# Moving the fetches of attention parts to one DMA queue in the output projection of a four-layer float32 kernel

## What was changed

- Part 2 is fetched at the end of the attention stage, behind parts 0 and 1, instead of behind the first seven loads of the weight ring.
- The fetches of parts 4 to 27 move from ScalarE's program to SyncE's. They stand behind the load of the weight block s + 7 of the same step, and wait as before for the last use of their buffer.
- The wait for the last combination store moves from ScalarE (ahead of part 8) and from step 12 of SyncE to a place ahead of SyncE's whole loop; the small fetch of `blocks` moves with it.
- The store of a summed block of product 2 (`keep`) is issued at its own step, not three steps earlier. The load of the weight block s + 7, which reuses that block's buffer, waits for the store to have landed, as before, and now comes directly behind it.
- The semaphores of the stage before are cleared at step 40 instead of 60.

```diff
--- before.py
+++ after.py
@@ -2442,7 +2442,7 @@
                     if sc == U - 2:
                         sp.wait_ge(pages_v, copied_v(G - 1))
                         sp.wait_ge(pages_g, copied_g(G - 1))
-                        for q, last in enumerate((NB // 4, 3 * NB // 4)):
+                        for q, last in enumerate((NB // 4, 3 * NB // 4, NB // 2)):
                             for k in (last - 2, last - 1):
                                 sp.wait_ge(*quads.landed(k))
                             S["parts"].fetch(sp, q)
@@ -2818,23 +2818,24 @@
 
             for s in range(8, 8 + NA):
                 raw(s)
-            parts.fetch(sp, 2)
             for k in (uses - 2, uses - 1):
                 sp.wait_ge(*before_q.landed(k))
             parts.fetch(sp, 3)
             store_combos(sp, uses - 1)
+            sp.wait_ge(*before_c.landed(uses - 1))
+            blocks.fetch(sp)
             for s, (p, k, ns) in enumerate(steps):
-                if s == 12:
-                    sp.wait_ge(*before_c.landed(uses - 1))
-                    blocks.fetch(sp)
-                if s + 3 < N:
-                    keep(s + 3)
+                keep(s)
                 if s >= 8:
                     raw(s + NA)
+                for q in range(len(parts.keys) - 4):
+                    if last_step[q] == s:
+                        sp.wait_ge(b_lo, tile_at[s + 1])
+                        parts.fetch(sp, q + 4)
                 if s == 12:
                     sp.wait_ge(w_lo, 8)
                     w.fetch(sp, 0)
-                if s == 60:
+                if s == 40:
                     before.clear(sp)
                 if s == N - 28:
                     sp.wait_ge(y_added, 8)
@@ -2902,12 +2903,6 @@
             high(1)
             for s in range(N):
                 high(s + 2)
-                for q in range(len(parts.keys) - 4):
-                    if last_step[q] == s:
-                        act.wait_ge(b_lo, tile_at[s + 1])
-                        if q == 4:
-                            act.wait_ge(*before_c.landed(uses - 1))
-                        parts.fetch(act, q + 4)
                 if s == 16:
                     w.high(act, 0)
                 if s in (30, 32, 34, 36):
```

## What the kernel has to compute

```python
def _L2_cond_ref(x, Wq, Wk, Wv, Wo, ...):
    ...
    probs = jax.nn.softmax(scores, axis=-1)
    o = jnp.einsum('bhqk,bkhd->bqhd', probs, v_all)
    o = o.reshape(bsz, seqlen, HQ * D)            # 64 x 32 tokens, 32 heads of 128
    return jnp.einsum('bse,de->bsd', o, Wo)       # Wo is 512 x 4096
...
x = x + _L2_ffn_ref(_L2_cond_ref(x, ...), ...)
```

## Baseline

| | before |
|---|---|
| device time, median of 3 | 3355.04 us (3351.37 to 3357.38) |
| the profiled execution's own time | 3357.38 us |
| its span | 3355.5 us |
| TensorE (PE) busy | 3239.2 us, 97% of the span |
| VectorE (DVE) busy | 2479.3 us, 74% |
| ScalarE (ACT) busy | 1839.8 us, 55% |
| GpSimd (POOL) busy | 1588.0 us, 47% |
| DMA, mean over the span | 192 GB/s |

### One profiled run, no edit

How to read it: one execution, slowest core, us unless ns; L and a number is a source line. 1 busy time by engine, 2 the same in 40 slices (tenths; PEclk the granted TensorE clock), 3 DMA queues, 4 the chain that set the end, 5 groups by cost and what they waited for, 6 DMA issues and landing times. The chain is left out here.

```text
span 3355.5 us, 70368 instructions
## 1 busy us (share of the span) xinstructions
PE 3239.2 (97%) x22206; PEld 2990.1 (89%) x22206; DVE 2479.3 (74%) x6389; ACT 1839.8 (55%) x4523; POOL 1588.0 (47%) x2658
## 2 busy tenths in 40 slices
PE   6799999999899999999899999999999999999999
PEld 5688899988778888888899999999999999788877
DVE  6444644445477777878899999989999999687774
ACT  4323322233227777888666666666666666655522
POOL 0231100000007878887677777767777776043102
PEclk9899999999999999999999999999999999999999
DMA  5413422334545554555767776766777676888753
GB/s 209 137 56 74 128 81 83 84 106 131 189 165 170 182 175 168 182 183 197 242 236 240 240 245 234 241 199 227 241 240 240 234 245 236 297 322 286 259 186 104
DMA packets 406731, 645.41 MB, mean 192 GB/s; under 512 B 43289, under 2 KB 275545, under 8 KB 389466
## 3 DMA queue, kind: packets, MB, share of 16 engines
q1 hardware_dynamic: 361690, 452.15, 40.4%
q0 software_dynamic: 19712, 138.42, 12.8%
q10 hardware_dynamic: 24960, 50.33, 4.1%
HBM read 440.74 MB, written 200.02 MB: 191 GB/s over the span
## 5 line engine op out<-in xcount | busy, mean ns | idle before, releaser
L2654 PE MATMUL l2a_x<-l2a_pt,l2a_V 128*128 128x128 f32 x4096 | 542.4, 275 | 3.9 <-DVE l2a_pn L2588 2.8
L2654 PEld LDWEIGHTS l2a_x<-l2a_pt,l2a_V 128*128 128x128 f32 x4096 | 498.5, 192 | 5.2 <-issue 5.2
L2566 DVE CUSTOM_DVE_ANT_0 l2a_sm<-l2a_s,l2a_B 128x544 f32<-128x544 f32 x512 | 367.3, 717 | 72.1 <-PE l2a_s L199 65.3
L2520 ACT ACTIVATE l2a_p<-l2a_sm,l2a_st 128x544 f32<-128x544 f32 x512 | 380.4, 743 | 44.3 <-DVE l2a_st L2566 44.1
L2346 POOL CAST keys<-cache 128x256 fp32r x750 | 303.0, 451 | 189.1 <-issue 156.8
L2505 ACT ACTIVATE l2a_pt<-l2a_t 128x512 f32<-128x512 f32 x512 | 304.2, 594 | 89.9 <-PE l2a_t L2637 88.5
L2578 DVE TENSOR_SCALAR l2a_p<-l2a_p,l2a_st 128x512 f32<-128x512 f32 x512 | 308.8, 603 | 18.3
L2346 POOL CAST l2a_K<-cache 128x256 fp32r x768 | 304.6, 445 | 16.2 <-issue 16.2
L2637 PE MATMUL l2a_t<-ident,l2a_p 128*128 128x128 f32 x2048 | 307.3, 273 | 5.2 <-ACT l2a_quads L2513 5.2
L2513 ACT ACTIVATE l2a_quads<-l2a_x 128x128 f32<-128x128 f32 x512 | 142.1, 278 | 279.2 <-PE l2a_x L2655 279.2
L2069 POOL MEMSET l2q_eps<- 128x5 f32 x1 | 0.1, 103 | 620.6 <-DMA s_x<-moe_xr 620.6
(11 more groups left out here) (1028 smaller groups left out, 8975.1 us busy)
## 6 DMA issues: line engine op xcount, KB each, us to landing
s_qT<-l2q_qo SPq DMA_DIRECT2D x128, 512.0 KB, 2.9
part<-s_ao ACTq DMA_DIRECT2D x24, 2048.0 KB, 12.2
head<-s_qT SPq DMA_DIRECT2D x64, 512.0 KB, 5.9
l2a_Q<-s_qT SPq DMA_DIRECT2D x64, 512.0 KB
s_ao<-l2a_combos SPq DMA_DIRECT2D x64, 512.0 KB
s_kn<-l2q_ko SPq DMA_DIRECT2D x128, 128.0 KB
head<-s_kn SPq DMA_DIRECT2D x32, 512.0 KB, 5.7
s_ao<-l2a_quads SPq DMA_DIRECT2D x64, 256.0 KB, 2.2
```

Source lines behind the costliest of these rows:

```text
L2520: act.activation(prr[sc % 6][:, :].rearrange("p (k g j) -> p g k j", k=4, j=8), smr[sc % 2][:, :].rearrange("p (g k j) -> p g k j", k=4, j ...
L2566: dve.tensor_tensor_reduce(out=smr[sc % 2][:, :], in0=ps_s[sc % 2][:, 224:768], in1=Br[g % 2][:, :], scale=-SCALE, scalar=3e38, op0=ALU.ad ...
L2654: pe.matmul(px[:, P:256], V[:, k * D + hg * P:k * D + hg * P + P], pt[:, k, :], start=k == 0, stop=False)
```

## Expected

The prediction took TensorE as the limit where the change acts. It summed 16 us of stalls, plus 3 us for lower clock, less 2 us gained at the start, to +17 us: 3372 us, range 3348 to 3392.

## On the chip

Slower: a run takes 0.98% more time than it did.

| | before | after |
|---|---|---|
| device time, median | 3356.21 us (3351.37 to 3363.18, 4 runs) | 3389.11 us (3388.51 to 3392.41, 4 runs) |
| ratio | | 1.0098, 95% interval 1.0079 to 1.0118 |
| span of the profiled execution | 3355.5 us | 3384.1 us |

A forecast was written before the change was run, and what follows sets the result against it.

The forecast's parts named there:

- TensorE is the limit and a ring of seven blocks hides the loads: Where the change acts, TensorE is busy 40.00 of 40 us; seven weight blocks give 19 us, about 6 us already used.
- A chain of store, landing, load and next store of 3.5 us a step against 2.7 us: Product 2, 16 steps: SyncE waits at once for each store, estimated 3.5 us per step against TensorE's 2.7 us.
- the second jam: Product 2: second time the store stands behind two 2 MB parts in SyncE's queue, forecast to add about 12 us.
- Two parts of 2 MB in front of the store in one queue, 12 us, twice: Product 2: the store queues behind 4.2 MB of parts at 354 GB/s, 12 us, and this happens twice.
- 16 us of stalls from two jams and the drift: Product 2: first jam and small lags use the ring's 13 us plus some 4 us; the second adds about 12 us.
- the drift: Product 2: SyncE's loop at 3.5 us per step falls behind TensorE by a forecast 0.8 us a step.
- the end of the sum: The forecast's stall total ended with product 2's second pair of parts: together 16 us.
- 3 us for the lower clock: After the stalls, a lower clock was forecast to cost 3 us.
- 2 us gained at the opening: Near the start, part 2 moved forward takes 2 MB from the jam: 0 to 3 us gained, 2 us in the sum.
- The stall of 3.1 us: TensorE's one loss near the start, 3.1 us, with SyncE 8.3 us behind the combination store and a lower clock after.
- The way to the other side: Ring absorbs both jams, parts spare the weights, opening stall goes: 3350 us; faster by over 0.2% had 0.17.

## Afterwards

### Why the prediction was right in direction and too small

The main cause of the 33 us: the change made SyncE wait for a store that it had issued just before. In each of the 16 steps of product 2 SyncE loads the weight block seven steps ahead into the buffer whose sum it has just stored, so it must wait for that store. With the store issued three steps early and nothing else altered, the kernel after takes 3354.3 us instead of 3389.1 us, as fast as the kernel before beside it (3354.0 us). The late store alone, put into the kernel before, costs 18 us (3372.4 against 3354.0 us). The other 15 us appear only where the late store also stands behind the parts in SyncE's queue; the parts in that queue cost nothing by themselves.

In the traces products 1 to 6 took 297.8 us instead of 266.0 us, 31.8 us more. Point by point:

- **TensorE is the limit and a ring of seven blocks hides the loads** was right. The loss appeared only when the ring had run empty: SyncE stood for 13.3 us from 2961 us of the trace on, and TensorE waited for the first time at 2993 us.
- **A chain of store, landing, load and next store of 3.5 us a step against 2.7 us** was right in kind: 3.75 us were measured before the second jam and 3.4 us behind it. The size was luck in part. No sum stood behind the 3.5 us; the store had taken 6.2 us to land in the median of the kernel before, and took 3.3 us in the kernel after. It is a chain because each next store is issued only after the load that waited for the last. With the store issued by ScalarE, just as late, the kernel takes 3354.6 us. Lateness by itself is thus harmless; the serial order of store, wait and load is not.
- **Two parts of 2 MB in front of the store in one queue, 12 us, twice** was right: from the store to the next load it took 13.3 and 13.2 us. With the parts in ScalarE's queue and the store late in SyncE's it took at most 7.5 us. The Trainium skill ("DMA: Bandwidth & Descriptors", "Queues, rings and completion order") says that each DMA engine takes turns between its queue rows, a packet at a time. The traces agree: a store issued 3.3 us behind two parts of the other queue landed in 7.0 us, while these parts took 13.4 us, and behind parts of its own queue the load had to wait 13 us for it. The Trainium skill ("DMA: Bandwidth & Descriptors", "Rules for kernel authors") says that spreading DMAs over issuing engines does not help bandwidth and only saves issue time. No run here gained bandwidth by it (the kernel after with the early store, all parts on SyncE, is as fast as before); what the queue decided here is how long a small transfer stands behind large ones.
- **16 us of stalls from two jams and the drift** came out: the waits of TensorE up to the third pair of parts are 3.2 us of drift, 11.6 us and 1.1 us of drift, 15.9 us. That it fits so well is luck in part. I let the ring absorb 13 us. By an estimate from the block that was loaded at 3000.71 us and first used at 3007.58 us, SyncE was 20 us late before the second jam (13 us in the first jam and 7 x 1.0 us of drift) and TensorE 4.4 us, so the ring and the head start of the splitting absorbed some 16 us. The lag was larger than I had it, and so was what the ring takes.
- **The step that failed is the end of the sum.** I let it stop with the second jam. The third pair of parts (14 and 15), issued ahead of the weight blocks of product 3 by a SyncE that was late and a ring that was empty, cost another 9.0 us. I had the queue order for it at hand, and did not ask in what state the ring would be when product 2 was over. A lag that has used up a buffer is not paid once; until the ring is full again, every later delay passes straight to TensorE. That the lag and not the queue order was the reason is shown by the kernel after with the early store: same order, seven blocks ahead instead of two, no wait. In the kernel after itself the ring filled during the 9.0 us, and the fourth pair cost nothing.
- **3 us for the lower clock** was too little. After each long stall TensorE starts slowly: the matmuls start 0.43 us apart, as they did in the kernel before at a granted clock of 0.50 (the lower level, 1.2 GHz), and 0.23 us apart later. This lasts 3.1 us behind the first and 6.1 us behind the second stall, 4.4 us more in all than the same matmuls take at 0.23 us each. The granted clock of the four stretches of 20 us from 3000 us on is 0.88, 0.87, 0.81 and 0.93. Products 2 and 3 took 32.1 us more than before, of which 24.9 us are waits; of the other 7.2 us, 4.4 us are the clock and 2.8 us are spread mostly over the ten stops and restarts, a term that I did not have.
- **2 us gained at the opening** did not come: the opening, from the last attention output to product 1, took 53.7 us in the kernel after and 54.5 us before. The stall of 3.1 us became 1.7 us, but the wait at the entry grew from 1.7 to 3.4 us, because SyncE took longer to issue its last stores behind three parts. Part 2 early, alone, changes nothing in the median (ratio 0.9999). Besides, the stall that it should remove occurs in one execution and not in another of the same opening.
- **The way to the other side**, that the ring absorbs both jams, was half right: it does absorb two waits of 5 us but for 1.2 us, as the kernel after with the early store shows, but not 13 us twice with a drift of 1 us a step between.

In sum: forecast 16 + 3 - 2 = 17 us; measured in products 1 to 6 15.9 + 9.0 + 7.2 us in products 2 and 3, less 0.3 us in the others, 31.8 us.

### What to carry to other kernels

When an engine both stores a buffer and then waits for that store before it refills it, look at what stands between the two: the lead that the store had is the slack, and other work must go on between issue and wait, or the loop becomes a chain of DMA latencies. A small store that someone waits for at once does not belong in the queue that carries the 2 MB transfers; with three steps of lead it did no harm there. And when you add up delays, carry the fill of the ring along to the end of the phase behind: with a full ring the third jam cost nothing, with an empty one 9 us.

### What the hardware showed that I had not expected

- Issuing takes long behind large transfers of the same queue: one instruction for 128 KB, behind two parts, took 3.35 and 3.52 us to issue where it usually took 0.43 us, and at the end of the attention three parts took 6.3 to 7.9 us where two took 1.7 and 3.1 us. SyncE's program stands still meanwhile, and the two small stores behind the three parts took 2.6 to 2.9 us, behind two parts 0.8 and 1.6 us, which is what delayed the entry into the stage.
- The opening of the same instructions varied by 3.7 us between two profiled executions, with and without the stall of 3.1 us and the low clock behind it. A stall seen in one trace at a place where DMA is busy 97% of the time need not be there in the median run.
